# Gating the first expert layer inside the delta layer, block by block, and routing it two batches at a time

## The diff under test

The delta layer takes the pairs of batches one after the other (blocks 0 to 15, then 16 to 31). The residual goes into one of 20 row buffers in on-chip memory instead of a tile that is stored. One step later each block is gated there: statistics on VectorE, root on ScalarE, normalising and the base (normalised plus residual) on GpSimd, turning and logits on TensorE. The base, which the expert layer's output starts from, is stored instead of x1. After block 15 and after block 31 sixteen tiles are routed at once; a running count per expert is carried over. The first sixteen tiles are scattered two per step, the last sixteen together at the end. The weights of the first experts are loaded into the memory of the projection weights once those are used up. `expert_layer` is gone; the function `experts`, which served the second expert layer, now serves both. To make room, some buffers share memory (`X` with `U`, `sq` with `Y`, `KQ` with the expert rows).

```diff
@@ delta_layer
+    GATE, ROUTE, SEND = 4, 5, 6
+    NR = 20
-        wq, wk, wv = (sb(n, [P, KD, H * DH]) for n in ("wq", "wk", "wv"))
+        wk, wq, wv = (hand.w1[:, u] for u in range(3))
-        x_res = sb("x_res", [P, 2, D])
-        y = sb("y", [P, 2, D])
+        row = sb("row", [P, NR, ROW])
+        base = sb("base", [P, D])
+        def place(b):
+            return b // NCH, b % NCH
@@ sync
             def residual_rows(b):
-                since(sp, w_ok, b - 1)
-                load(x_res, b, r_in)
+                if b >= NR:
+                    sp.wait_ge(pair_sent[(b - NR) // 2], 32)
+                load(row[:, b % NR, 0:D], b, r_in)
             def store(b):
-                c, u = b // 2, b % 2
-                sp.wait_ge(w_ok, b + 1)
+                u, c = place(b)
+                sp.wait_ge(base_ok, b + 1)
                 for j in range(2):
-                    sp.dma_start(x1[2 * u + j, c * C:(c + 1) * C, :], y[HALF[j], u]).then_inc(stored[u], 16)
+                    sp.dma_start(base_out[2 * u + j, c * C:(c + 1) * C, :], base[HALF[j]]).then_inc(base_out_ok, 16)
+            def expert_weights(b):
+                if b == NB - 1:
+                    sp.wait_ge(k_ps, NB)
+                    sp.wait_ge(q_ps, NB)
+                    sp.wait_ge(v_ps, NB)
+                    for u in range(3):
+                        sp.dma_start(hand.w1[:, u], W1[u].rearrange("(k p) f -> p k f", p=P)).then_inc(hand.w_in[u], 16)
...
-            steps([(blocks_out, 1), (tokens, -2), (residual_rows, 2), (blocks_in, 1), (store, 3),
-                   (inverses_out, 1), (inverses_in, 1)])
+            steps([(blocks_out, 1), (tokens, -2), (residual_rows, 2), (blocks_in, 1), (store, GATE),
+                   (inverses_out, 1), (inverses_in, 1), (expert_weights, 2)])
+            for i in range(NCH // 2):
+                sp.wait_ge(pair_sent[i], 32)
+            sp.wait_ge(rest_sent, 16 * NCH)
+            for e in range(RB):
+                sp.dma_start(hand.rows_of(e), hand.slots_t[e]).then_inc(hand.rows_in[e], 16)
@@ gpsimd
+            def m_normalise(b):
+                pool.wait_ge(m_rstd_ok, b + 1)
+                since(pool, mt_ps, b)
+                since(pool, base_ok, b)
+                here = row[:, b % NR]
+                pool.tensor_scalar(m_xn[:], here[:, 0:D], here[:, D:D + 1], here[:, D + 1:D + 2],
+                                   ALU.subtract, ALU.mult).then_inc(xm_ok, 1)
+            def keep_base(b):
+                pool.wait_ge(xm_ok, b + 1)
+                since(pool, base_out_ok, 32 * b)
+                pool.tensor_tensor(base[:], m_xn[:], row[:, b % NR, 0:D], ALU.add).then_inc(base_ok, 1)
+            def send(b):
+                i = b - NCH + 1
+                if i == 0:
+                    pool.wait_ge(emptying, 16 * PIECES)
+                    pool.wait_ge(slot_ok, 1)
+                if 0 <= i < NCH // 2:
+                    send_rows(2 * i, 2, pair_sent[i])
+                if b == NB - 1:
+                    pool.wait_ge(slot_ok, 2)
+                    send_rows(NCH, NCH, rest_sent)
-            steps([(expand, 2), (expand_turned, 2), (levels, 1)])
+            steps([(expand, 2), (expand_turned, 2), (levels, 1), (m_normalise, GATE), (keep_base, GATE), (send, SEND)])
@@ scalar
-            steps([(squares, 0), (keep_rest, 2), (keep_inverse, 2), (norms, 0), (deviation, -1), (keep_queries, 0),
-                   (keep_first, 2), (keep_xc, -1), (keep_keys, 0), (exp_z, -1), (keep_answers, 2)])
+            steps([(squares, 0), (keep_rest, 2), (keep_inverse, 2), (norms, 0), (deviation, -1), (m_deviation, GATE),
+                   (keep_queries, 0), (keep_first, 2), (keep_xc, -1), (keep_keys, 0), (keep_m_turned, GATE),
+                   (exp_z, -1), (m_exponentials, ROUTE), (keep_answers, 2)])
@@ vector
             def residual(b):
-                dve.tensor_tensor(y[:, u], rest[:, 0, 0:D], x_res[:, u], ALU.add).then_inc(w_ok, 1)
+                here = row[:, b % NR, 0:D]
+                dve.tensor_tensor(here, rest[:, 0, 0:D], here, ALU.add).then_inc(w_ok, 1)
+            def m_statistics(b):
+                dve.wait_ge(w_ok, b + 1)
+                dve.bn_stats(m_bn[:], row[:, b % NR, 0:D]).then_inc(m_stats, 1)
+                dve.wait_ge(m_stats, b + 1)
+                dve.bn_aggr(row[:, b % NR, D:D + 2], m_bn[:]).then_inc(m_moments, 1)
+            def m_inverse_root(b):
+                dve.wait_ge(m_std_ok, b + 1)
+                dve.reciprocal(row[:, b % NR, D + 1:D + 2], m_std[:]).then_inc(m_rstd_ok, 1)
...
-                   (add_second, 2), (substitute(11, 14), 1), (scale_u, 2), (substitute(14, SUB), 1), (turn, 1),
-                   (rates_z, -1), (residual, 3), (rates, -1), (new_state, 2)])
+                   (substitute(8, 11), 1), (add_second, 2), (substitute(11, 14), 1), (scale_u, 2),
+                   (substitute(14, SUB), 1), (turn, 1), (choose, ROUTE), (rates_z, -1), (residual, 3), (rates, -1),
+                   (m_statistics, 3), (keep_logits, GATE), (new_state, 2), (keep_counts, ROUTE), (assign, ROUTE)])
@@ tensor
             def gram(b):
+                since(pe, mt_ok, b - GATE + 1)
+                since(pe, lg_ok, b - GATE + 1)
+                since(pe, cn_ok, (b - ROUTE + 1) // NCH)
...
-                   (turn_keys, 0), (turn_x, -1), (second, 2), (answer_state, 2), (solve, 2), (project, 3), (rates, -1),
-                   (answer_new, 2), (new_state, 2)])
+                   (turn_keys, 0), (turn_x, -1), (second, 2), (answer_state, 2), (solve, 2), (m_turn, GATE), (project, 3),
+                   (rates, -1), (answer_new, 2), (m_logits, GATE), (m_counts, ROUTE), (new_state, 2)])
@@ seq_kernel
-    delta_layer(nc, consts, x, Wq, Wk, Wv, Wbeta, b_beta, Wout, x1, (slots0, slots1))
-    expert_layer(nc, "m0", consts, x1, Wr, None, W1, None, W2, None, cap0, True, x2, slots0)
+        hand = Handover(nc, ctx, "m0", cap0, slots0, C_PAIR, 2, 3 * HP * 2 * 2 * C)
+        delta_layer(nc, consts, x, Wq, Wk, Wv, Wbeta, b_beta, Wout, (slots0, slots1), Wr, W1, W2, cap0, slots0, x2, hand)
+        experts(nc, "m0", W1, None, W2, None, cap0, x2, hand)
```

More of the change, by code:

```diff
@@ L43 @@
 C_ALL = C_RANK + 8
+C_TRI2 = C_ALL
+C_ONE2 = C_TRI2 + P
+C_FIRST = C_ONE2 + P
+C_PAIR = C_FIRST + P
 def shape_constants():
-    c = np.zeros((P, C_ALL), np.float32)
+    c = np.zeros((P, C_PAIR), np.float32)
     row = np.arange(P)[:, None]
@@ L61, in shape_constants @@
     c[:, C_RANK:C_RANK + 8] = 8 - np.arange(8)[None]
+    col = np.arange(P)[None]
+    c[:, C_TRI2:C_TRI2 + P] = (row // C == col // C) & (row <= col)
+    c[:, C_ONE2:C_ONE2 + P] = row // C == col // C
+    c[:, C_FIRST:C_FIRST + P] = (row < C) & (col >= C)
     return c
@@ L93, in __call__, with __init__, sb, rows_of @@
         return self.regs[:len(values)]
-def delta_layer(nc, consts, x, Wq, Wk, Wv, Wbeta, b_beta, Wout, x1, emptied):
+E_N = 8
+F = 1024
+NT = B * S // P
+RB = 3
+class Handover:
+    def __init__(self, nc, ctx, name, cap, slots, columns, w2_ready, row_words):
+        def sb(n, shape, dt=F32):
+            return ctx.enter_context(nc.sbuf_tensor(f"{name}_{n}", shape, dt))
+        self.nrow = cap // P if cap % P == 0 else 2
+        self.rp = cap // self.nrow
+        self.cst = sb("cst", [P, columns])
+        self.w1 = sb("w1", [P, 3, KD, F])
+        self.w2 = [sb(f"w2_{u}", [P, F // P * D]) for u in range(w2_ready)]
+        self.b1 = sb("b1", [P, E_N, F // P])
+        self.rows = sb("rows", [P, row_words])
+        self.slots_t = slots.rearrange("(e j p) d -> e p j d", j=self.nrow, p=self.rp)
+        self.w_in = [nc.alloc_semaphore(name=f"{name}_w_in{u}") for u in range(3)]
+        self.rows_in = [nc.alloc_semaphore(name=f"{name}_rows_in{u}") for u in range(RB)]
+        self.held = self.w_in + self.rows_in
+    def rows_of(self, e):
+        n = self.nrow * ROW
+        return self.rows[0:self.rp, e % RB * n:(e % RB + 1) * n].rearrange("p (j d) -> p j d", d=ROW)
+def delta_layer(nc, consts, x, Wq, Wk, Wv, Wbeta, b_beta, Wout, emptied, Wr, W1, W2, cap, slots, base_out, hand):
     NB = 2 * NCH
+    GATE, ROUTE, SEND = 4, 5, 6
+    NR = 20
+    FAR = float(2 * E_N * cap)
     held = []
@@ L125, in delta_layer @@
         x_ln = sb("x_ln", [P, 2, D])
-        x_res = sb("x_res", [P, 2, D])
-        y = sb("y", [P, 2, D])
+        row = sb("row", [P, NR, ROW])
+        base = sb("base", [P, D])
+        wr = sb("wr", [P, KD, E_N])
+        m_bn = sb("m_bn", [P, 6])
+        m_std = sb("m_std", [P, 1])
+        m_xn = sb("m_xn", [P, D])
+        m_xT = sb("m_xT", [P, KD, P])
+        logit = sb("logit", [P, NB, E_N])
+        shifted, ex, mask, hot, where = (sb(n, [P, NCH, E_N]) for n in ("shifted", "ex", "mask", "hot", "where"))
+        top, m_sum, prob, rank, pos, over, slot = (
+            sb(n, [P, NCH]) for n in ("top", "m_sum", "prob", "rank", "pos", "over", "slot"))
+        chosen = sb("chosen", [P, E_N])
+        carry = sb("carry", [P, E_N])
```

(184 more changed lines are left out.)

461 lines of the change are left out of this document (95 added, 366 removed).

## The program it belongs to

```python
# B, S, D = 4, 1024, 256; H, DH = 16, 64; 8 experts, F = 1024
x = x + delta_net(layernorm(x))    # Q, K, V, beta; scan over S:
    #   W_new = W + beta * outer(v - W @ k, k);  o = W_new @ q;  then @ Wout
x = x + experts0(layernorm(x)):
    cap    = int(1.25 * B * S / E)                 # 640
    probs  = softmax(t @ Wr);  idx = argmax(probs);  pmax = max(probs)
    pos    = cumsum(onehot)[idx] - 1               # over all tokens, in order b, s
    kept   = pos < cap
    disp   = zeros(E * cap, D).at[idx * cap + pos].add(t * kept)
    eout   = relu(disp @ W1) @ W2
    out    = where(kept, eout[slot] * pmax, t)
```

## Baseline

| | |
|---|---|
| time, median of 3 runs | 3184.81 us (3183.59 to 3190.29) |
| profiled execution | 3183.32 us, span 3181.5 us |
| busy share of the span | TensorE 91%, VectorE 53%, ScalarE 36%, GpSimd 13% |
| blocks at full pipeline, 100 to 900 us | TensorE 726 us of 800 busy, VectorE 494 us; granted clock 0.98 to 0.99 |
| gating and routing, 1100 to 1220 us | TensorE 47 us of 120 busy; granted clock 0.50 |

### Its profile

One profiled execution on the slowest core, in us unless ns is written; L12 is line 12 of the kernel. 1 busy time (PEld: TensorE's weight loads), 2 busy tenths in 40 slices (PEclk: granted clock), 3 DMA queues, 4 the chain that ended last, 5 costly groups with the idle time before them and its releaser, 6 DMA issues. The chain is left out here.

```text
span 3181.5 us, 75458 instructions
## 1 busy us (share of the span) xinstructions
PE 2900.1 (91%) x32168; PEld 1846.5 (58%) x32168; DVE 1674.1 (53%) x3857; ACT 1161.0 (36%) x1978; POOL 423.1 (13%) x272
## 2 busy tenths in 40 slices
PE   5989898998899647999699999999999999999979
PEld 3767676767677545777444445444554445454556
DVE  3656565656666432222356554666556664656531
ACT  2333232323232110000355553555435553555421
POOL 1232323222222242111000000000000000000011
PEclk8999999999999757999899999999999999999979
DMA  5232323232332442220400001000010000000123
GB/s 173 46 57 43 62 43 62 43 60 45 52 53 45 103 147 89 83 83 18 109 1 1 1 1 40 1 1 13 1 40 1 1 6 1 27 1 1 67 84 109
DMA packets 363375, 144.16 MB, mean 45 GB/s; under 512 B 284746, under 2 KB 351157, under 8 KB 363041
## 3 DMA queue, kind: packets, MB, share of 16 engines
q1 hardware_dynamic: 340226, 100.95, 14.5%
q10 hardware_dynamic: 17056, 27.26, 2.5%
q0 software_dynamic: 5760, 11.12, 1.0%
HBM read 83.78 MB, written 59.48 MB: 45 GB/s over the span
## 5 line engine op out<-in xcount | busy, mean ns | idle before, releaser
L1449 ACT ACTIVATE at_E<-at_ring,at_ntop 128x1024 f32<-128x1024 f32 x512 | 571.0, 1115 | 722.3 <-DVE at_ntop L1548 722.2
L1548 DVE TENSOR_REDUCE at_ntop<-at_ring 128x1 f32<-128x1024 f32 x512 | 603.2, 1220 | 246.6 <-PE at_ring L1829 246.5
L1829 PE MATMUL at_ring<-m_rows,at_K 64*128 64x512 f32 x2048 | 510.3, 617 | 3.0 <-ACT at_E L1449 2.6
L1866 PE MATMUL at_mix<-at_E,at_Vs 128*64 128x512 f32 x2048 | 495.9, 605 | 0.0
L1829 PEld LDWEIGHTS at_ring<-m_rows,at_K 64*128 64x128 f32 x2048 | 176.8, 186 | 331.2 <-issue 167.6
L1785 PEld LDWEIGHTS at_ring<-m_w,m_w 128*128 128x128 f32 x1016 | 173.8, 190 | 203.4 <-issue 189.4
L1785 PE MATMUL at_ring<-m_w,m_w 128*128 128x256 f32 x1016 | 287.6, 407 | 0.6 <-ACT m_w L1431 0.6
L1866 PEld LDWEIGHTS at_mix<-at_E,at_Vs 128*64 128x64 f32 x2048 | 124.2, 136 | 181.2 <-issue 156.8
L458 DVE TENSOR_TENSOR dl_part<-dl_TB,dl_blk 128x1 f32<-128x1 f32 (+14 forms) x480 | 151.8, 316 | 130.0 <-DMA dl_blk<-dl_g_blocks 119.9
L1555 DVE RECIPROCAL at_rsum<-at_esum 128x2 f32<-128x2 f32 x256 | 42.3, 165 | 273.2 <-ACT at_E L1449 268.8
L355 ACT ACTIVATE dl_sq<-dl_low 128x1024 f32<-128x1024 f32 x32 | 32.8, 1024 | 413.9 <-PE dl_low L544 413.9
(11 more groups left out here) (220 smaller groups left out, 4016.2 us busy)
## 6 DMA issues: line engine op xcount, KB each, us to landing
dl_g_blocks<-dl_G SPq DMA_DIRECT2D x64, 256.0 KB, 3.9
m_w<-L_ffn_W ACTq DMA_DIRECT2D x16, 1024.0 KB, 7.7
m_w<-L_ffn_w ACTq DMA_DIRECT2D x10, 1024.0 KB, 6.4
dl_t_blocks<-dl_TB SPq DMA_DIRECT2D x32, 256.0 KB, 2.7
slots<-dl_empty SPq DMA_DIRECT2D x25, 260.0 KB, 8.1
m_w<-L_ffn_w SPq DMA_DIRECT2D x6, 1024.0 KB, 8.6
m_rows<-slots SPq DMA_DIRECT2D x8, 650.0 KB, 4.2
dl_x_ln<-L_attn_x SPq DMA_DIRECT2D x64, 64.0 KB, 3.8
```

The lines of the kernel that those rows point to most:

```text
L1449: act.activation(E[:, i], ring[(2 * g + h) % 3][:].rearrange("p i s -> p (i s)"), ACT.Exp, bias=ntop[:, i:i + 1], accum_out=esum[:, i:i + ...
L1548: dve.tensor_reduce(ntop[:, i:i + 1], ring[(2 * g + h) % 3][:].rearrange("p i s -> p (i s)"), AX.X, ALU.max, negate=True).then_inc(ntop_ok, 1)
L1829: last = pe.matmul(ring[(2 * g + h) % 3][:, q], K[HEAD[h], n % 2, t * P:(t + 1) * P], Q[HEAD[h], n % 2, q * 512:(q + 1) * 512], start=True ...
L1866: last = pe.matmul(mix[HEAD[h], q], Vs[:, i], E[:, i, q * 512:(q + 1) * 512], start=(t == 0), stop=(t == TB - 1))
```

## A guess before measuring

Bounds: the gap between delta layer and experts, and the block period through SyncE's queue with TensorE 90% busy. 3185 - 80 (gap) - 30 (blocks) + 7 (first routing) gives about 3082 us, range 3040 to 3122.

## Measured

Run time went down by 3.7%.

| | before | after |
|---|---|---|
| time, median of 4 runs | 3184.2 us (3178.76 to 3190.29) | 3065.9 us (3060.86 to 3067.33) |
| ratio | | 0.963, 95% interval 0.9616 to 0.9645 |
| span of the profiled execution | 3181.5 us | 3063.4 us |

What follows compares the result with a forecast made beforehand.

Steps and rivals of the forecast that it cites:

- the gap as forecast: Between delta layer and experts: about 125 us falls to 44 (gate 5, routing 8, scatters 21, landing 10), about 80 less.
- the block's two terms: Delta layer, each block: 2.0 us gained, 0.9 and 0.2 us paid; 0.9 us left, 30 us over 32 blocks.
- The term of SyncE's slack: Delta layer, each block: SyncE issues the Gram blocks sooner once the store leaves the chain, until G bounds: 2.0 us gained.
- The term of the gate's price: Delta layer, each block: two transposes and two narrow products on TensorE cost 0.9 us, one more reciprocal 0.2 us.
- The routing in mid-layer: The first routing, inside the delta layer, gives 7 us back.
- The strongest way to the other side: Delta layer: the gate's handoffs over five engines delay each step by over 3 us, 32 times, giving 3195 us; slower 0.04.

## Looking back

### Why the prediction was right: the gap as forecast, the block's two terms both too large

**The main cause is the gap between the delta layer and the experts.** It fell from 129.1 us (1089.64 to 1218.73) to 45.5 us (1058.02 to 1103.50): 83.6 of the 118 us. The prediction had estimated 44 us for the new gap and 80 us saved, and its parts came near: 4.6 us for the last block's gate (5 estimated), 9.3 for the routing (8), 31.6 from the slot numbers to the first product (31). Of the 83.6 us, 60.6 is the reload of x1 and the gate of all 32 tiles at once, which stood ahead of the routing (65.2 us before); only 2.2 is the routing itself, which takes nearly as long for 16 tiles as for 32; 20.8 us is 16 of 32 scatters that now run inside the delta layer. With half of the bulk gate left out the kernel before lost 20 us (3179.58 to 3159.56); with half of its scatters left out it lost 21 us (3182.84 to 3161.89), close to 16 times the 0.98 + 0.30 us of one scatter in the trace. Both were gained in full: these parts of the gap ran under nothing else. The rest (the reload and the other half of the gate) was read from the trace and not tried by itself.

**The second cause is a store's place in a queue.** The prediction said that SyncE, which issues all transfers of a block in program order, held up the loop by issuing the store of y between the residual and the inverses, and that the new store would leave that chain. This was right. In the kernel before, with the store alone issued one step later and nothing else changed, the time fell by 50 us, to 3132.49 us. In the changed kernel, with the store made to wait for the residual again, it rose by 48 us, to 3114.02 us. In the changed kernel the inverses are issued 0.41 us after the turn begins, where before it was 2.41 us. The change's other edits to the loop, the order of the batches and the loads of the residual rows without a wait, are not what made blocks shorter. The granted clock moved along: from 100 to 900 us it was 0.98 before, 1.00 with the store later and in the changed kernel, and 0.98 with the store put back. What part of the 50 us the clock gave, and what part the earlier issue, was not separated.

The Trainium skill says (DMA: Bandwidth & Descriptors, Issuing engines are not separate DMA queues) that issuing from several engines saves only the sequencer's time to start the transfers, "which is usually small relative to the DMA itself". In this case it was not small where it counted: two copies took 1.92 us to issue, where the store's median time from issue to landing is 2.3 us, and that time, once in each of 32 blocks, with the wait ahead of it, was worth 50 us although no byte less was moved.

**The term of SyncE's slack was too large.** The prediction took 2.0 us a block, the time for which SyncE's queue held the Gram blocks after G was done, from one block of the trace. Over 28 blocks the medians are 1.71 us apart (6.26 and 7.97 us behind the turn), and G came 0.23 us later once the queue was free, so the later store alone brought the Gram blocks forward by 1.45 us and the mean period down by 1.4 us (32.36 to 30.95).

**The term of the gate's price was also too large, and by more.** The prediction took 0.9 us a block for two transposes and two narrow products on TensorE and 0.2 for a reciprocal on VectorE. Against the kernel before with the later store, the changed kernel shows G 0.35 us later and a median period 0.19 us longer (30.87 against 30.68); the mean, without the block of the first routing, is 0.07 us longer (31.02 against 30.95). The two kernels differ in the order of the batches and the row loads too, so this is the net of all of it. The work is there: TensorE's two pieces take 0.44 and 0.61 us. In part they fill waits that TensorE had anyway. Its waits from 100 to 900 us (us in total, times, longest), first of before:

```profile
PE dl_chain L521 <- POOL dl_T L314: 47.7, 24, 2.7
PE dl_low L559 <- DVE dl_K L434: 15.9, 17, 1.7
PE dl_low L521 <- ACT dl_OT L392: 6.9, 23, 0.3
```

then of before with the later store:

```profile
PE dl_low L559 <- DVE dl_K L434: 30.6, 25, 1.9
PE dl_chain L521 <- POOL dl_T L314: 10.5, 14, 2.4
PE dl_low L521 <- ACT dl_OT L392: 7.4, 25, 0.3
```

and of after:

```profile
PE dl_low L797 <- DVE dl_K L579: 32.4, 26, 2.0
PE dl_chain L759 <- POOL dl_T L402: 3.9, 6, 1.3
...
PE dl_low L759 <- ACT dl_OT L522: 0.3, 1, 0.3
```

The Gram product used to wait some 0.3 us a block for the answers' copy on ScalarE (`dl_OT`); the logits stand just there now, and that wait is gone. The wait for GpSimd's inverses (`dl_T`) shrank with the store's move from 47.7 to 10.5 us, and with the gate to 3.9. The three waits together fell from 48.5 to 36.6 us between the last two lists, some 0.45 us a block; what took up the rest of the 1.05 us these rows do not show. With the logits made twice in the changed kernel (0.45 us more on TensorE in each block) G came 0.21 us later, and the kernel took 13.5 us longer, so further work there is not free.

Both terms were too large, and in the forecast they have opposite signs: 0.9 us a block stands against some 1.3 us (mean period 32.36 to 31.02, without the block of the first routing), and 30 us over the blocks against 39.4. That the two came this near is in part luck, since one error made up for part of the other.

**The routing in mid-layer was sized right.** The prediction gave 7 us back for it. The turn before and the turn after the first routing are 37.7 us apart, against 31.0 for the mean of the other blocks, so 6.6 us (timeline of after, turns on VectorE):

```profile
651.18 0.38 DVE L613 COPY dl_TB<-dl_TB 128x256 f32<-128x256 f32 x1
...
688.84 0.38 DVE L613 COPY dl_TB<-dl_TB 128x256 f32<-128x256 f32 x1
```

**What the prediction left out is the end of the layer.** From the last turn to the last residual the kernel before takes 33.4 us (1056.24 to 1089.64), with the later store 28.6 us (1015.16 to 1043.76), and the changed kernel 34.6 us (1023.40 to 1058.02). So the store's move gave some 5 us there, and the change lost 6 again. The trace of after shows where, on TensorE in the last step:

```profile
1052.43 0.50 PE L894 MATMUL dl_low<-m_cst,dl_m_xn 128*128 128x128 f32 x2 [2.83 <-POOL dl_m_xn L434]
...
1052.72 5.26 PE L885 MATMUL dl_rest<-dl_wout,dl_OT 128*128 128x256 f32 x16
```

The turn of block 30's normalised rows stands ahead of the last projection in TensorE's order, and it waited 2.83 us for GpSimd. The projection then took 5.26 us instead of 3.62 one step before; the mean granted clock was 1.00 from 1046 to 1052 us and 0.72 from 1052 to 1058. The last two residuals are 11.80 us apart (1046.22 and 1058.02), against 5.96 us in the kernel before with the later store: that is 5.8 of the 6 us. This was read from the trace and not tried by a run. Together with 6.6 for the routing and 1.6 for everything else up to the last turn it makes up, within rounding, the 14.3 us by which the changed kernel's last residual comes later than in that run.

**The sum.** 3185 - 80 - 30 + 7 was forecast, 3082 us. Measured in the profiled executions: 83.6 from the gap; 39.4 from the blocks, less 6.6 for the routing in mid-layer and 1.2 for the end of the layer, which is 31.6 up to the last residual; and 2.9 behind the first product: 118.1 in all. The 2.9 us need not be the change's: with only the store moved, half of the scatters or half of the gate left out, the kernel before also took 1959.7 to 1960.8 us from the first product to the end, and only its unedited execution took 1962.8. The strongest way to the other side, handoffs of the gate holding up each step by 3 us, came in one step, the last (2.83 us). In the other steps the gate's chain over five engines runs one step behind, and 0.07 to 0.19 us a block is all that the periods show of it.

### What to carry to other kernels

Here, work that stood alone between two stages was worth its whole duration where it was left out or moved into the stage ahead, and it cost less there than its own length, in part because it filled waits that the stage's engines had anyway: read those waits before pricing moved work at its full length. Also look at the last steps of the stage, where the loop's other work runs out and the moved work's handoffs come to light. In a loop whose period runs through one issuing queue, look at the order of issues: a transfer that nobody waits for (a store) must not stand ahead of one that the loop waits for. Changing only the position of that store, a two-line edit, gave 50 us without the large change, so its effect is not to be credited to moving the gate.

### What the runs showed of the hardware that was not expected

- Two adjacent loads or stores of token rows, 64 KB each, took SyncE between 1.1 and 2.8 us to issue in the blocks shown and their neighbours. The load of the residual rows took 2.24 us in the block shown of before and 1.23 us in the same place of the kernel with the later store; what made the difference was not tried.
- GpSimd's normalising of 128x256 elements with two scalars per partition took 1.22 us, its addition of two 128x256 tiles 0.72 us. VectorE does the same normalising form in 0.41 us.
- TensorE was busy for 754 of the 800 us from 100 to 900 us after the change, at a granted clock of 1.00 (2.4 GHz); before, for 726 us at 0.98 to 0.99. Of the waits that are left to TensorE in that stretch, the wait for the normalised keys on VectorE, 32.4 us, is the largest.
